# Two stores of each attention round issued from ScalarE's DMA queue instead of SyncE's, in a token-deduplicating transformer layer with 64 experts

**Profiler page.** The page is one execution under the profiler, slowest core; times in us unless marked ns, Lnnn a source line. Parts: engine busy times, 40 slices in busy tenths (PEclk is TensorE's granted clock), DMA queues, the critical chain, the costliest instruction groups (busy, mean ns, idle before and its releaser), DMA issues.

```text
span 678.3 us, 10697 instructions
## 1 busy us (share of the span) xinstructions
PE 566.7 (84%) x2384; PEld 339.8 (50%) x2385; DVE 293.0 (43%) x867; ACT 165.4 (24%) x430; POOL 253.9 (37%) x232
## 2 busy tenths in 40 slices
PE   0579989279899981589999999999999999999768
PEld 0535757147576660245555555555555555556322
DVE  4747767057585857213322333333233233322222
ACT  0305354035362721011111111111121111111102
POOL 2020332120505056424454454444554444545500
PEclk9889999759998996599999999999999999999969
DMA  8103999910000000329889898999999898983356
GB/s 252 49 16 111 379 277 257 338 49 0 31 15 31 15 31 0 84 92 256 264 265 272 263 262 263 271 275 273 282 283 266 262 263 259 245 231 79 58 180 235
DMA packets 62908, 124.43 MB, mean 183 GB/s; under 512 B 16639, under 2 KB 20735, under 8 KB 62768
## 3 DMA queue, kind: packets, MB, share of 16 engines
q1 hardware_dynamic: 45600, 104.13, 48.0%
q0 software_dynamic: 17296, 20.16, 14.2%
HBM read 103.13 MB, written 38.39 MB: 209 GB/s over the span
## 4 chain that ended last, share of the span: by engine, by line
PE 35%; issue 22%; DMA 20%; DVE 11%; POOL 6%; DVEq 3%; ACT 1%; POOLq 0%; SPq 0%; ACTq 0%
DMA wo_nat<-xn_rows,gidx 14%; PE bank L1228 14%; PE bank L1251 9%; POOL expert_lists L490 4%; PE bank L1215 3%; DVEq L974 3%; PE bank L1267 2%; DMA wq_nat<-xn_rows,gidx 2%; PE bank L1244 2%; PE bank L1026 2%; DMA expert_lists<-list_rec,dest 1%; POOL w_row L479 1%; DVE wkv_nat L1006 1%; DMA y_odd_rows<-ids_row_i,sidx 1%; DVE ids_row_i L788 1%
## 5 line engine op out<-in xcount | busy, mean ns | idle before, releaser
L1228 PE MATMUL bank<-room,wo_nat 128*128 x520 | 179.0, 487 | 1.0 <-ACT wo_nat L643 0.9
L1251 PE MATMUL bank<-room,picked 96*128 x256 | 120.5, 593 | 0.0
L1228 PEld LDWEIGHTS bank<-room,wo_nat 128*128 128x128 f32 x520 | 93.5, 190 | 53.1 <-issue 1.4
L983 DVE SCALAR_TENSOR_TENSOR is_e<-bank,lists,attn 128x192 f32<-128x192 f32 x65 | 27.2, 418 | 157.1 <-ACT attn L649 157.1
L649 ACT ACTIVATE attn<-bank 128x192 f32<-128x192 f32 x65 | 21.5, 331 | 267.4 <-PE bank L1228 267.4
L533 POOL DMA_INDIRECT wo_nat<-xn_rows,gidx x34 | 35.6, 1048 | 84.2 <-DVE wkv_nat L1006 71.1
L490 POOL DMA_INDIRECT expert_lists<-list_rec,dest x48 | 54.1, 1128 | 32.8 <-DVE my_slot L839 20.6
L533 POOL DMA_INDIRECT wq_nat<-xn_rows,gidx x34 | 35.6, 1047 | 78.8 <-DVE gidx L977 44.1
L1251 PEld LDWEIGHTS bank<-room,picked 96*128 96x128 f32 x256 | 44.2, 193 | 30.8 <-issue 30.8
L643 ACT COPY wo_nat<-bank 128x512 f32<-128x512 f32 x66 | 38.7, 586 | 52.4 <-PE bank L1215 48.2
L616 ACT ACTIVATE wq_nat<-bank,negmax 128x128 f32<-128x128 f32 x160 | 45.2, 372 | 15.0 <-DVE negmax L862 14.9
(11 more groups left out here) (241 smaller groups left out, 760.5 us busy)
## 6 DMA issues: line engine op xcount, KB each, us to landing
room<-in_L_ffn_w_gate_dram SPq DMA_DIRECT2D x64, 384.0 KB, 4.3
room<-in_L_ffn_w_up_dram SPq DMA_DIRECT2D x64, 384.0 KB, 7.7
room<-in_L_ffn_w_down_dram SPq DMA_DIRECT2D x64, 384.0 KB, 16.3
xn_rows<-zeros SPq DMA_DIRECT2D x1, 4096.0 KB, 13.9
y_even_rows<-zeros SPq DMA_DIRECT2D x1, 4096.0 KB, 25.2
y_odd_rows<-zeros SPq DMA_DIRECT2D x1, 4096.0 KB, 29.1
out_dram<-wq_nat SPq DMA_DIRECT2D x16, 256.0 KB, 2.0
room<-y_even_rows SPq DMA_DIRECT2D x3, 512.0 KB, 6.3
```

The lines of the kernel that those rows point to most:

```text
L1228: last = mm(bank[2 + u][:, 0:2 * I], xgT[u][:, c, :], wgu[:, bass.ds(slot, 1), :, c * I:(c + 1) * I].rearrange("p o w i -> p (o w) i"), st ...
L1251: last = mm(bank[6 + u % 2][:, :], hidT[u % 2][:, c, :], wdn[:, bass.ds(slot, 1), c * D:(c + 1) * D].rearrange("p o n -> p (o n)"), start= ...
```

**Timings so far.**

| what | value |
|---|---|
| time, median of 3 (lowest to highest) | 681.79 us (679.93 to 685.35) |
| profiled execution | 680.1 us, span 678.3 us |
| busy: PE / DVE / POOL / ACT | 84% / 43% / 37% / 24% |
| DMA over the span | 209 GB/s |
| clearing of `y_even`: issued, issue to landing | at 63.05 us, 25.2 us |
| store of `h2` (`y_even_rows<-h`), median issue to landing | 2.0 us |
| store of `xn` (`xn_rows<-xn`), median issue to landing | 2.1 us |
| `lexp` (L633), first and last start | 92.6 and 256.3 us |

**Task.**

```python
h = W.at[token_indices].add(delta)[x]                    # 16 x 128 x 512, f32
h = h + attn(layernorm(h))                               # 32 heads of 16, 8 KV heads, softmax, w_o
z = layernorm(h)
scores = softmax(z @ gate_weight.T); topk_w, topk_idx = top_k(scores, 8); topk_w /= sum(topk_w)
g = ragged_dot(sorted_tokens, w_gate, group_sizes)       # 64 experts, 512 -> 192
u = ragged_dot(sorted_tokens, w_up, group_sizes)
out = ragged_dot(silu(g) * u, w_down, group_sizes)       # 192 -> 512
h = h + sum(out * topk_w)
```

**Modification.** The two stores of a round leave SyncE's program and stand in ScalarE's, between the copies that serve the next tile's queries and the exponential of the router's logits. The wait for the two cleared tensors goes with them, and ScalarE's waits on `h2_ready` and `xn2_ready` are written with the kernel's helper `hold`, a wait followed by an increment of an unused semaphore. Transfers, addresses, sizes and all other waits are the same.

```diff
@@ SyncE
             ntiles = sp.value_load(ntiles_i[0:1, 0:1], min_val=1, max_val=B)
-            sp.wait_ge(rows_cleared, 32)
-            with sp.Fori(0, ntiles) as n:
-                sp.wait_ge(h2_ready, n * 2 + 2)
-                sp.dma_start(y_even[bass.ts(n, P), :], h2[:, :]).then_inc(h2_stored, 16)
-                sp.wait_ge(xn2_ready, n + 1)
-                sp.dma_start(xn_dram[bass.ts(n, P), :], xn[:, :]).then_inc(rows_stored, 16)
@@ ScalarE
                 nc.scalar.copy(xnT[:, :, :].rearrange("p c t -> p (c t)"), bank[4][:, :]).then_inc(xn2T_ready, 1)
                 transposed_queries(n + 1)
+                act.wait_ge(rows_cleared, 32)
+                hold(act, h2_ready, n * 2 + 2, held)
+                act.dma_start(y_even[bass.ts(n, P), :], h2[:, :]).then_inc(h2_stored, 16)
+                hold(act, xn2_ready, n + 1, held)
+                act.dma_start(xn_dram[bass.ts(n, P), :], xn[:, :]).then_inc(rows_stored, 16)
                 act.wait_ge(lmax_ready, n + 1)
                 nc.scalar.activation(lexp[:, :], bank[5][:, 0:E], ACT.Exp, bias=lmax[:, 0:1],
                                      accum_out=lsum[:, 0:1]).then_inc(lexp_ready, 1)
```

**After the run.** Change in run time: -2.7%.

The changed kernel takes 663.70 us (median; 660.86 to 665.04) against 680.86 us before (679.87 to 685.35): ratio 0.973, 95% interval 0.9672 to 0.9787. The profiled execution took 664.84 us with a span of 663.1 us, 15.2 us less than the 678.3 us of before.

The account below looks back on a forecast made before the run. Four of five attention rounds were taken to run on compute, the second to stall VectorE on the h2 store. Sum: 681.8 - 18.7 (wait) + 1 (ScalarE's issues) = 664 us, 8 times in 10 between 659.5 and 671.

Parts of the forecast that it names:

- the h2 store's wait: Second attention round: VectorE stands still 19.55 us until the h2 transfer to y_even lands, against 0.84 us in the first.
- The gain from the wait: VectorE's second-round wait on the h2 store falls from 19.55 to 0.84 us, a gain of 18.7 us, all on the path.
- ScalarE's extra work: Two store issues per round on ScalarE, about 0.8 us; under the first round's loads 1 to 3 us each, 1 us allowed.
- the two issues: Each round's two store issues, about 0.8 us, fit in ScalarE's idle 1.30 us before lexp and 0.99 us before first probabilities.
- The rest: The later stages were to shift as a whole, with no term of their own in the sum.
- The way to a slower kernel: ScalarE's issue held up until about 136 us, losing some 44 us of compute: about 707 us; slower by over 1%: 0.04.

**Why the prediction was right.**

The forecast was 664 us; the kernel takes 663.7 us, against 680.86 us before.

**The main cause.** In the second attention round of the kernel before, VectorE stood for 19.55 us until the first round's store of h2 had landed, because that store stood in SyncE's queue behind 24 expert-weight loads and the clearing of a 4 MB tensor. Its issue took 19.19 us and it landed 28.1 us after the issue began. On ScalarE's queue, empty but for these stores, it lands in 7.9 us, the wait is gone, and the interval between the router exponentials of rounds 1 and 2 falls from 53.61 to 36.19 us. These 17.4 us account for the measured gain, 17.2 us between the medians. Of them 15.9 us are the wait itself, and 1.5 us come from TensorE, which stood idle in the stall and ran the products behind it at a granted clock of 0.50 instead of 1.00.

**That it was the queue, and not the earlier time, was shown by a run.** With the stores still on ScalarE's queue but issued at 108.43 us, behind the issue of all that SyncE had to send, the store landed in 8.6 us, VectorE did not wait, and the kernel took 0.981 of the time of before (0.971 to 0.991). With both stores on SyncE and only the clearing put behind them, the store landed in 19.3 us, the stall was 11.05 us and the ratio 0.982 (0.977 to 0.987). So what stands ahead in the same queue sets the landing: 28.1 us behind loads and clearing, 19.3 us behind the loads alone. The Trainium skill, DMA: Bandwidth & Descriptors, section on queues, rings and completion order, has each DMA engine take turns between the queues that have work for it, packet by packet; the 8.6 us beside 28.1 us for stores issued at the same moment agree. The same page of the Trainium skill, section "Issuing engines are not separate DMA queues", says that initiating transfers on several engines saves only the sequencer's time to initiate them. Of the 19.5 us between 28.1 and 8.6 us the shorter issue is 18.8 us (0.41 against 19.19), and by that alone the sentence would hold. But the store on SyncE's queue whose issue took only 0.34 us landed after 19.3 us, with only the loads issued ahead of it, while the one that landed after 8.6 us on ScalarE's had the loads and the clearing issued ahead of it; in this the case differs from the page, and the measurement decides. What several queues do to total bandwidth no run here tests.

**Both stores had to move.** The prediction spoke of the h2 store's wait alone. With the xn store alone put back on SyncE, VectorE stood 14.54 us ahead of the normalisation that overwrites xn, and the kernel took 678.58 us, 0.996 of the time of before (0.992 to 1.001). The second wait is hidden behind the first in the trace of before; had only one store been moved, the forecast by the visible wait would have failed.

**The gain from the wait was put at 18.7 us and was 15.9 us.** The 18.7 us are the first addition's wait, 19.55 us, less 0.84 us, which was taken for that addition's normal wait. A round has two such additions, one for each half of the columns, and 0.84 us belongs to the second; the first's is 1.01 us, and the first came 18.5 us earlier. The second came 17.6 us earlier, since its product lay ready after the stall. The normalisation behind them came only 15.9 us earlier: it also needs the inverse root from GpSimd, which had finished its scatters during the stall, while in the changed kernel it was busy with them until 122.94 us, so VectorE waited 2.36 us for the root and not 0.68. The prediction had no term for this second wait behind the first.

**The clock was left out, and it gave back 1.5 + 1.4 us.** In the kernel before, TensorE came out of the stall at a granted clock of 0.50 and was back at 1.00 only from 150 us on. In the changed kernel the clock there is 1.00, so the same products reach the router's exponential in 4.67 us instead of 6.17, and the next interval is 1.4 us shorter.

**ScalarE's extra work was put at 1 us in the first round and cost nothing that shows.** Its issues took 0.43 and 0.34 us under the loads, overlapped with copies already handed over, and the idle time ahead of the next exponential stayed 1.30 us. In the rounds behind, the two issues were taken to fit in ScalarE's idle time, and they did: undisturbed rounds take 36.18 to 36.19 us, against 36.20 us before.

**The rest shifted, but not as a whole.** A later round took 1.7 us more at a mean clock of 0.83, and the stretch behind the attention rounds was 2.0 us longer in this execution. The prediction had neither. With the 1.4 us of the clock and 0.1 us in the round between they come to -2.2 us in the profiled execution, which is why its span fell by only 15.2 us; executions of the changed kernel differ by 4 us among themselves (660.86 to 665.04). Why the clock dropped in that later round is open; all four other kernels traced show such a drop in one or two of the later rounds as well.

**That the sum came within 0.4 us is in part luck.** The wait was put 2.8 us too high and ScalarE's cost 1 us too high, and the clock's 2.9 us were left out, as was what the later stretches took back.

**The way to a slower kernel** was that ScalarE's issue would be held up as SyncE's had been. It wasn't: 0.43 us against 19.19 us. The long issue was seen only on the queue that had the backlog.

**What to carry to other kernels.**

When an engine waits once for a small store, compare that store's longest issue and its longest time to landing with the medians: 19.19 us beside 0.33, and 28.1 us beside 2.0, say that it stood behind a backlog. A short issue alone doesn't say the opposite, as the store with an issue of 0.34 us and a landing after 19.3 us shows. Move it to a queue without a backlog, and move every store whose buffer is wanted in the same stretch, because a second wait can hide behind the first. Size the gain at the instruction from which the critical engine goes on, not at the first that is held up: other engines catch up during a stall, and what they did there has to be waited for again once it is gone. If TensorE is idle in the stall, look at the clock at which it comes out.

**What the runs showed of the hardware.**

- The issue of a transfer on ScalarE overlaps its running copies: it took 0.34 to 0.43 us and no time that shows from the compute around it, at full DMA load (share 1.04 between 90 and 110 us).
- The same 256 KB store, issued at the same moment with the same traffic outstanding, landed in 28.1 us on the queue with the backlog and in 8.6 us on the other one; in the rounds behind, with the DMA engines nearly idle (share 0.01 to 0.12), it lands in 2.0 us on either (the medians).
- Behind 24 loads and a 4 MB clearing the issue of that store on SyncE's queue took 19.19 us; behind the loads alone it took 0.34 us, and the store still landed only after 19.3 us.
- In the kernel with the clearing put behind the first stores, the traffic ran at 244 to 270 GB/s up to 125 us, while the expert loads were under way, and at 408 GB/s between 130 and 135 us, with the 4 MB clearing in flight, at about the same busy share of 1.02 to 1.06. An estimate of when a backlog has drained must take the rate of what is ahead.
- TensorE, without work from 122.4 to 140.07 us, came out of that stretch at a granted clock of 0.50, and products that take 4.67 us at 1.00 took 6.17 us.
